# Reordered front, fills in the rounds, and a coupling load that waits for the gathers

### What does this kernel compute?

```python
# x: (8, 256, 512), cond: (8, 512), coupling: (512, 512), bias: (512,)
ix = (cond + 1) * 0.5 * 511                      # a place on the axis of 512
i0 = floor(ix); w1 = ix - i0
x = x + (1 - w1) * x[:, :, i0] + w1 * x[:, :, i0 + 1]     # indices clipped

def derivative(q, p, drive):
    dq = q - q**3 / 3 - p + drive + tanh(q) @ coupling.T + bias
    dp = 0.08 * (q + 0.7 - 0.8 * p)
    return dq, dp

q = p = cond
for t in range(256):                             # a Runge-Kutta step of 4 stages, DT = 0.01
    q, p = rk4_step(q, p, x[:, t])               # both clipped to +-20
    trace[:, t] = q
return x + trace
```

### What was edited?

Six things are done at once. (1) SyncE issues the two loads of the coupling only after GpSimd has issued its fourth gather. (2) VectorE's front is put in another order: the blends of the gathered rows stand between the small steps of the march, and the row index takes fewer operations. (3) The clipped fp16 copy of the coupling, made by VectorE in eight pieces in rounds 1 and 2, is made in four pieces: two ahead of the rounds, one in round 0, and the last by GpSimd. (4) The running sums inside a cell, built by TensorE with `nought` and `step_eye` in seven matmuls for each block, are built by GpSimd in seven chained operations into `bridge`, and TensorE adds them with one matmul for each block. (5) The reference point is that of round 1 and no longer of round 2, its sums are split over the ends of rounds 1 and 2, the drive's part of `sums` is laid at the end of round 0, and both halves of p are filled in round 3. (6) In the loop, an add of `mean` is folded into the constant of `cubic`, and the first two adds of y stand after `begin_brief`.

```diff
-REFERENCE = 2
+REFERENCE = 1
+OWN_LAST = scaled(MEAN_SHARE + REACH[3])
...
@@ sync
             sp.dma_start(eye[:], identity).then_inc(eye_loaded, 16)
+            sp.wait_ge(gather_asked, 1)
             for b, cs in sets:
                 sp.dma_start(coup[:, cs], coupling[:, cs]).then_inc(coup_loaded[b], 16)
@@ scalar
                 if r == REFERENCE:
                     a.activation(tanh_ref[:], pair[:, :, 1:], ACT.Tanh, scale=0.5).then_inc(tanh_ref_ready, 1)
-                    act.wait_ge(ref_summed, 1)
-                    a.activation(sums_ref[:], of_ref, ACT.Copy).then_inc(ref_ready, 1)
+            act.wait_ge(ref_summed, 1)
+            a.activation(sums_ref[:], of_ref, ACT.Copy).then_inc(ref_ready, 1)
@@ tensor
                 if r == 0:
                     drive_of_cells(NC - 1)
+                    for h in range(NB):
+                        base_of_drive(h)
+                elif r == 1:
                     pe.wait_ge(fill_eyes_ready, 1)
-                    bridge(0, range(L - 1))
-                elif r == 1:
+                    pe.wait_ge(bridged, L - 1)
                     pe.wait_ge(less_sum_ready, 1)
-                    shares(filled[0], less_sum[:, 0], False)
-                    bridge(1, range(2))
-                elif r == 2:
-                    bridge(1, range(2, L - 1))
-                    shares(filled[1], less_sum[:, 1], False)
+                    for h in range(NB):
+                        t.matmul(filled[h], step_eye[:], bridge[:, :, steps(h)], start=True, stop=False)
+                        shares(filled[h], less_sum[:, h], False)
                     pe.wait_ge(tanh_ref_ready, 1)
...
+                    reference_sums(range(1))
+                elif r == 2:
+                    reference_sums(range(1, NC)).then_inc(ref_summed, 1)
                 else:
...
                     fill_p(0)
+                    pe.wait_ge(ref_ready, 1)
+                    fill_p(1)
             pe.wait_ge(q_part_ready, 1)
             for h in range(NB):
                 shares(filled[h], q_part[:, h], True).then_inc(fill_ready, 1)
-            pe.wait_ge(ref_ready, 1)
-            base(0)
-            fill_p(1)
-            base(1)
+            for h in range(NB):
+                base_of_reference(h)
+            pe.wait_ge(sweep_eyes_ready, 1)
@@ gpsimd
             for c in range(NC):
                 g.indirect_dma_start(...).then_inc(gathered[c], 16)
+                if c == ASKED_FIRST:
+                    pool.sem_inc(gather_asked, 1)
...
-            scaled_eye(eye_half, 1.0)
+            scaled_eye(eye_half, 1.0).then_inc(bump_eyes_ready, 1)
+
+            pool.wait_ge(drive_half_ready, NC)
+            g.tensor_copy(in_cell[:, :, :, 1], drive_half[:, :, eighths(0)]).then_inc(bridged, 1)
+            for j in range(2, L):
+                pool.wait_ge(bridged, j - 1)
+                g.tensor_tensor(in_cell[:, :, :, j], in_cell[:, :, :, j - 1], drive_half[:, :, eighths(j - 1)], ALU.add).then_inc(bridged, 1)
+
             scaled_eye(minus_eye, -1.0)
...
             scaled_eye(p_rest_eye, P_REST).then_inc(sweep_eyes_ready, 1)
+            pool.wait_ge(coup_loaded[1], 16)
+            g.tensor_scalar(coup_half[:, NC - 1], coup[:, NC - 1], -HALF_MAX, HALF_MAX, ALU.max, ALU.min).then_inc(half_ready, 1)
             scaled_eye(eye_brief, 1.0)
@@ vector, the rounds
+            couple_in_half(0)
+            couple_in_half(1)
             for r in range(ROUNDS_ON_PATH):
...
-                    else:
-                        for i in range(4 * (r - 1), 4 * r):
-                            j, part_of = i // 2, slice((i % 2) * N // 2, (i % 2 + 1) * N // 2)
-                            dve.wait_ge(coup_loaded[j // 2], 16)
-                            v.tensor_scalar(coup_half[:, j, part_of], coup[:, j, part_of], -HALF_MAX, HALF_MAX, ALU.max, ALU.min).then_inc(half_ready, 1)
...
                     axpy(known_part[:], sums_w[0], STEP, bend[:]).then_inc(known_part_ready, 1)
+                    couple_in_half(2)
@@ vector, the loop
                 if k == 3:
                     dve.wait_ge(mean_ready[h], 1)
-                    v.tensor_tensor(mean[:, h], mean[:, h], here, ALU.add).then_inc(mean_ready[h], 1)
-                    dve.wait_ge(mean_ready[h], 2)
...
-                dve.wait_ge(plain_drive_ready, NC)
-                for b, cs in sets:
-                    v.tensor_tensor(y[:, cs], plain_drive[:, cs], change[:, cs, 1:], ALU.add).then_inc(y_begun, 1)
                 feel(1)
...
                 axpy(begin_brief[:], cell_step[:], 1.0 / CELL, cell_change[1][:, :, :CELLS]).then_inc(steps_ready, 1)
+                dve.wait_ge(plain_drive_ready, NC)
+                for b, cs in sets:
+                    v.tensor_tensor(y[:, cs], plain_drive[:, cs], change[:, cs, 1:], ALU.add).then_inc(y_begun, 1)
```

More of the change, by code:

```diff
@@ L93 @@
 P_REST = sum(a - b for a, b in zip(P_ON_Q, P_HALF))
-WARM_UP, WARM_CHANGE = 24, 8
+WARM_UP = 24
+ASKED_FIRST = 3
 SWEEP_BOUND = 8e-2
@@ L134, in program @@
         start, bias_in = small_t[:, :NC], small_t[:, NC:]
-        place, beyond, upper, lower, bias_t, minus_bias, p_start, still = (sb(n, [P, NC]) for n in (
-            "place", "beyond", "upper", "lower", "bias_t", "minus_bias", "p_start", "still"))
-        row, near_row = (sb(n, [P, NC], I32) for n in ("row", "near_row"))
+        place, upper, lower, bias_t, minus_bias, p_start, still = (sb(n, [P, NC]) for n in (
+            "place", "upper", "lower", "bias_t", "minus_bias", "p_start", "still"))
+        row = sb("row", [P, NC], I32)
         eye, minus_eye, p_kept_eye = (sb(n, [P, P]) for n in ("eye", "minus_eye", "p_kept_eye"))
@@ L143, in program @@
         share_eye = [sb(f"share_eye{i}", [P, P], BF16) for i in range(4)]
-        eighth_eye, p_eye, step_eye, nought, eye_half = (sb(n, [P, P], FP16) for n in (
-            "eighth_eye", "p_eye", "step_eye", "nought", "eye_half"))
+        eighth_eye, p_eye, step_eye, eye_half = (sb(n, [P, P], FP16) for n in (
+            "eighth_eye", "p_eye", "step_eye", "eye_half"))
         lean_eye = [sb(f"lean_eye{j}", [P, P], FP16) for j in range(L)]
@@ L155, in program @@
         drive, plain_drive = (sb(n, [P, NC, T]) for n in ("drive", "plain_drive"))
-        drive_half = sb("drive_half", [P, NC, T], FP16)
+        drive_half, bridge = (sb(n, [P, NC, T], FP16) for n in ("drive_half", "bridge"))
         own_sum = sb("own_sum", [P, NC, MARCH])
@@ L232, in program @@
             "own_ready", "own_summed", "drive_ready", "drive_half_ready", "push_ready", "pull_ready", "at_ready", "legs_ready", "ramped"))
-        brief_ready, half_ready, lean_eyes_ready, p_eye_ready, fill_eyes_ready, sweep_eyes_ready, share_eyes_ready = (sem(n) for n in (
-            "brief_ready", "half_ready", "lean_eyes_ready", "p_eye_ready", "fill_eyes_ready", "sweep_eyes_ready", "share_eyes_ready"))
+        brief_ready, half_ready, lean_eyes_ready, p_eye_ready, fill_eyes_ready, bump_eyes_ready, sweep_eyes_ready, share_eyes_ready = (sem(n) for n in (
+            "brief_ready", "half_ready", "lean_eyes_ready", "p_eye_ready", "fill_eyes_ready", "bump_eyes_ready", "sweep_eyes_ready", "share_eyes_ready"))
         consts_set, p_begun, y_stored, y_free = (sem(n) for n in ("consts_set", "p_begun", "y_stored", "y_free"))
+        gather_asked, bridged = (sem(n) for n in ("gather_asked", "bridged"))
         act_go, pe_go, sp_go = (sem(n) for n in ("act_go", "pe_go", "sp_go"))
@@ L486, in drive_of_cells @@
                 m.then_inc(cells_driven, 1)
[L488 to L494, removed]
             def shares(to, steps_of, last):
@@ L518, in fill_p, with base_of_drive, base_of_reference, reference_sums @@
                 m.then_inc(p_fill_ready, 1)
-            def base(h):
+            def base_of_drive(h):
                 t.matmul(sums[h], eye[:], drive[:, :, steps(h)], start=True, stop=False)
+            def base_of_reference(h):
                 t.matmul(in_cells(sums[h], 0), eye[:], held(sums_ref[:, :, h * KB:(h + 1) * KB].unsqueeze(3), NC, KB, L), start=False, stop=False)
+            def reference_sums(chunks):
+                for c in chunks:
+                    for j in range(NC):
+                        m = t.matmul(of_ref[:, c], coup[:, j, P * c:P * (c + 1)], tanh_ref[:, j], start=c == j == 0, stop=c == j == NC - 1)
+                return m
             pe.wait_ge(eye_loaded, 16)
@@ L565, in _ @@
                     pe.wait_ge(p_bump_ready, 1)
-                    pe.wait_ge(sweep_eyes_ready, 1)
+                    pe.wait_ge(bump_eyes_ready, 1)
                     fill_p(0)
+                    pe.wait_ge(ref_ready, 1)
+                    fill_p(1)
             pe.wait_ge(q_part_ready, 1)
@@ L596, in _ @@
                         if k == 0 and h == 0:
-                            pe.wait_ge(half_ready, NC * SETS)
+                            pe.wait_ge(half_ready, NC)
                         pe.wait_ge(shift_ready[h], k + 1)
@@ L617, in _ @@
```

(62 more changed lines are left out.)

### What does the profiler show before the change?

How to read it: one execution, slowest core, us unless ns; L and a number is a source line. 1 busy time by engine, 2 the same in 40 slices (tenths; PEclk the granted TensorE clock), 3 DMA queues, 4 the chain that set the end, 5 groups by cost and what they waited for, 6 DMA issues and landing times. The chain is left out here.

```text
span 85.1 us, 1533 instructions; the slowest of 8 cores (81.3 to 85.1 us)
## 1 busy us (share of the span) xinstructions
PE 63.6 (75%) x522; PEld 42.6 (50%) x522; DVE 56.9 (67%) x151; ACT 35.5 (42%) x89; POOL 26.1 (31%) x81
## 2 busy tenths in 40 slices
PE   4999000899937987999989999997871999552930
PEld 4998000895626973654637466553441347330410
DVE  0707869806999918260068855999999999887350
ACT  6008949601606024050593996998700000920000
POOL 7378989989899940000000000000000000000000
PEclk9999965555999995559999999999999579985555
DMA  0489981000000000000000000000000000000033
GB/s 2 9 218 387 270 310 73 0 8 4 0 0 0 8 0 0 0 0 0 0 4 0 0 8 0 0 0 0 0 0 0 0 8 0 4 0 0 0 123 123
DMA packets 1480, 3.31 MB, mean 39 GB/s; under 512 B 320, under 2 KB 448, under 8 KB 1472
## 3 DMA queue, kind: packets, MB, share of 16 engines
q1 hardware_dynamic: 1152, 2.17, 8.9%
q0 software_dynamic: 320, 1.05, 3.8%
HBM read 2.69 MB, written 0.52 MB: 38 GB/s over the span
## 5 line engine op out<-in xcount | busy, mean ns | idle before, releaser
L601 PEld LDWEIGHTS bank<-shift,coup_half 128*128 128x128 f16 x128 | 7.4, 98 | 4.8 <-DVE shift L867 2.5
L601 PE MATMUL bank<-shift,coup_half 128*128 128x128 f16 x128 | 8.5, 219 | 1.0 <-DVE shift L867 0.4
L475 PE MATMUL bank<-ones 128*128 128x128 f32 x48 | 7.2, 322 | 1.2 <-POOL ones L670 1.2
L483 PE MATMUL bank<-drive_half,eighth_eye 128*128 128x32 f16 x32 | 2.6, 239 | 6.9 <-ACT drive_half L362 6.9
L475 PEld LDWEIGHTS bank<-ones 128*128 128x128 f32 x48 | 7.0, 236 | 1.2 <-POOL ones L670 1.2
L521 PE MATMUL bank<-drive,eye 128*128 128x512 f32 x8 | 5.8, 812 | 2.4 <-DVE q_end L724 2.4
L454 ACT ACTIVATE norm_tmp<-change 128x1024 f32<-128x1024 f32 x1 | 1.1, 1057 | 11.2 <-DVE change L927 11.2
L483 PEld LDWEIGHTS bank<-drive_half,eighth_eye 128*128 128x128 f16 x32 | 2.2, 127 | 7.0 <-issue 7.0
L522 PE MATMUL bank<-sums_ref,eye 128*128 128x512 f32 x8 | 5.0, 709 | 0.0
L422 ACT ACTIVATE tanh_q<-point 128x512 f32<-128x512 f32 x6 | 3.7, 622 | 2.4 <-DVE point L898 1.3
L683 POOL DMA_INDIRECT near_rows<-table,row x4 | 4.0, 1000 | 2.4 <-DVE row L736 1.6
(11 more groups left out here) (217 smaller groups left out, 167.5 us busy)
## 6 DMA issues: line engine op xcount, KB each, us to landing
coup<-coupling SPq DMA_DIRECT2D x2, 512.0 KB, 9.5
x_t<-x SPq DMA_DIRECT2D x2, 256.0 KB
out<-y SPq DMA_DIRECT2D x2, 256.0 KB, 2.0
eye<-identity SPq DMA_DIRECT2D x1, 64.0 KB
near_rows<-table,row POOLq DMA_INDIRECT x4, 7.6
small_t<-small SPq DMA_DIRECT2D x1, 4.0 KB, 1.7
```

Source lines behind the costliest of these rows:

```text
L475: t.matmul(unread, ones[:], ones[:], start=True, stop=True)
L483: t.matmul(of_drive[:, c], eighth_eye[:], drive_half[:, c, eighths(j)], start=c == j == 0, stop=c == NC - 1 and j == L - 1)
L601: m = t.matmul(into[:, c], coup_half[:, j, P * c:P * (c + 1)], shift[:, h, j], start=False, stop=c == j == NC - 1, skip_group_check=k > 0)
```

### How long did it take before?

| | |
|---|---|
| measured time, median of 3 | 86.64 us (86.64 to 87.84) |
| the profiled execution's own time | 86.86 us |
| its span on the slowest core (core 7) | 85.1 us; all cores 81.3 to 85.1 us |
| granted TensorE clock of core 7 | 0.827; the other cores 0.862 to 0.896 |
| busy: TensorE, VectorE, ScalarE, GpSimd | 75%, 67%, 42%, 31% of the span |
| first tanh_q of the loop | 42.62 us |
| coupling: its two DMAs issued | 2.6 and 3.1 us |
| the four gathers issued | 3.6 to 8.4 us |

### What was predicted before the run?

GpSimd's last memset was to bound the loop's start. Gains of 1.3 us there, 1.2 from mean and 0.65 from y, together 3.15, less 0.8 for TensorE's clock: 86.64 - 3.15 + 0.8 = 84.3 us, range 82.2 to 86.8.

### Did it help?

The kernel now needs 4.0% more time.

The changed kernel takes 90.41 us (90.26 to 90.48) where the kernel before took 86.64 us beside it: the ratio is 1.0399, with a 95% interval of 1.0308 to 1.0489. It is slower by 3.8 us. The forecast was 84.3 us, in a range of 82.2 to 86.8. A time in us is the median of all runs of a kernel, while a ratio compares fast runs alone, since in some executions the cores of one die run slower.

The account below looks back on a forecast made before the run.

Parts of the forecast that it names:

- which engine becomes the limit: Entry to the main loop: the limit moves to GpSimd, whose last memset (tally) lets ScalarE, TensorE and SyncE in.
- when GpSimd is done: GpSimd's list ahead of the loop: 17.5 + 4.2 + 17.05 + 2.1 = 40.9 us, tanh_q at 41.3, a gain of 1.3 us.
- The first term: GpSimd's list before the loop: its wait for four drive_half ends at about 17.5 us.
- The second term: GpSimd's list before the loop: seven chained 128x128 operations, estimated from minus_eye's 0.53 us, take 4.2 us with waits.
- The last term: Between GpSimd's last memset and tanh_q: entering the loop takes 0.4 us.
- how early the loop could open without the gate: Start of the main loop: with the fills moved and no other limit, it could start near 37 us.
- the rival: Before and early in the loop: GpSimd's operations cost twice, half clock for 5 us; 88.2 us; slower by over 2% had 0.09.
- the loop's own edits: Main loop: two adds of mean go, 1.2 us; two adds of y move under TensorE's spread, 0.65 us.
- TensorE's clock: TensorE ahead of the loop: idle some 3 to 4 us, so a lower granted clock early in the loop; 0.8 us charged.
- the coupling's start: Load of the coupling: asked for after the fourth gather at 8.4 us instead of 2.6, coup_brief about 0.8 us later.

### Why was the prediction wrong?

**The main cause of the outcome** is that the change put a wait for all of drive_half, and seven chained operations, into the middle of GpSimd's list of constants, while the end of that list is what lets ScalarE, TensorE and SyncE into the main loop: it is the loop's gate. The last memset moved from 30.7 to 43.0 us in the mean of the cores; q was filled at 40.5 us, and the first tanh of the loop started 1.4 us behind the memset, at 44.4 us. With the same work and only the signal, with its three memsets, given ahead of that wait, the kernel took 84.40 us for 90.41. With the chained operations given back to TensorE, and the drive's matmuls moved to the end of the fills for it, it took 85.12 us.

**Right: which engine becomes the limit.** The prediction said that the loop would open when GpSimd's last memset is done and not when q is filled. That held on all eight cores.

**Wrong: when GpSimd is done.** This is the step that failed. The prediction had tanh_q, the first tanh of the loop, at 41.3 us on the slowest core, and it came at 45.30 us. The 4.0 us are made up of these terms, on that core:

| term, us | predicted | measured |
|---|---|---|
| four drive_half ready, GpSimd goes on | 17.5 | 19.92 |
| seven chained operations | 4.2 | 6.05 |
| from minus_eye to the last memset, with the quarter of the coupling | 19.15 | 17.92 |
| from the last memset to tanh_q | 0.4 | 1.41 |
| tanh_q | 41.3 | 45.30 |

- The first term failed because the front was read as waiting for the coupling. The second half of the march was put behind the first blend, so ScalarE waited 3.02 us for pair, the first rough path that the march ends in, before it could begin the round's work and then drive_half. With VectorE's old order put back (the whole march and pair ahead of the blends), tanh_pair came at 14.57 us for 17.40 and the last drive_half ended at 17.93 us for 19.86 on the same core. That alone gave 1.2 us (89.19 us), since the gate swallowed the rest; with the signal early as well the kernel took 81.84 us, which is 2.6 us less than with the early signal alone.
- The second term was sized from a contiguous scaling of 0.53 us. On columns 8 elements apart in fp16 the copy took 0.76 us and an add 0.78 us, with 0.07 us between them. The Trainium skill, in "GPSIMD Engine Reference", section "Engine selection", puts operations with two inputs at about half of VectorE's speed and those with one near line rate. The trace does not bear out the second half: the copy, with one input, was as slow as the adds, and clipping a 128x512 quarter of the coupling, with one input and contiguous columns, took 1.92 us on GpSimd and 0.46 us on VectorE. Whether the first half holds, no run here shows, as none has these adds on VectorE.
- The last term was taken from ScalarE's 0.38 us between its work on p and the loop. There the signal had long been given. When the wait for it is what ends, it is 1.40 or 1.41 us on every core.

**Wrong: how early the loop could open without the gate.** The prediction said that the fills of q and p, moved into the rounds, would allow near 37 us. With only the signal given early it opened at 39.82 us in the mean and at 41.12 us on the slowest core, because of the late pair. With VectorE's old order as well it opened at 36.79 us in the mean and 37.90 us on the slowest core, so the moved fills can bring about what was forecast for them, but not behind the new front.

**Hidden: the other cores.** The prediction compared its 41.3 us with 42.62 us of core 7, the slowest. In the mean of the cores tanh_q came at 40.56 us before, and on five of the eight ahead of 41.3. A forecast gain of 1.3 us on the slowest core was thus a loss on most of the others, and left little room: the gate that came, at 41.3 to 43.9 us, set every core's start.

**Wrong: the sum of the rival.** The way to be not faster that the prediction named, chained operations at twice their estimate and half clock at the loop's start, was priced at 88.2 us. Twice 4.2 us would have put tanh_q at 45.5 us, which is 2.9 us later than before and not 1.0, and its sum would have been 90.1 us. Even that would have been near the measured 90.41 us by luck: the operations took 6.05 us and not 8.4, and the late drive_half stood in for the difference.

**Wrong in size: the loop's own edits.** They were booked with 1.85 us: 1.2 for an add of mean in each block, 0.65 for moving the adds of y. Done alone in the kernel before they gave 1.2 us (85.48 for 86.65 us): 1.0 us from the adds of mean and 0.3 us from the adds of y. The adds of y had filled time in which VectorE would have waited for TensorE: 0.81 us of wait stands there now.

**Right in kind, wrong in size: TensorE's clock.** The prediction charged 0.8 us for idle time of TensorE ahead of the loop. TensorE was idle for 3 us there, the granted clock was 0.66 in the loop's first 5 us, and the first 16 shift products took 1.87 us, for 1.05 us with the early signal. From tanh_q to the end of the span it took 43.01 us in the mean with the late gate and 41.53 us with the early one: 1.5 us. Of these, 1.1 us are there by the end of the first stage, where VectorE's second `point` starts 5.76 us behind tanh_q for 4.69. The other 0.4 us lie late in the loop, on four of the eight cores: core 3 had a clock of 0.50 from 70 to 75.5 us and TensorE held up the chain, while the kernel with the early signal had 1.00 in that stage. Why the clock falls in that stage in one kernel and not in the other was not taken apart.

**Wrong: the coupling's start.** The prediction had it asked for after the fourth gather, at 8.4 us. It was asked for at 3.50 us, while GpSimd worked on its gathers until 8.15 us. An increment that follows a gather in GpSimd's program did not wait for the gather to be worked off. The Trainium skill says in "GPSIMD Engine Reference", section "Instruction dispatch", that completion of an instruction gates whoever waits on its own semaphore and does not hold back the next instruction of that engine. The trace agrees: this increment was a separate instruction, tied to no gather, and SyncE passed at 3.50 us. So the wait did not do what the change was named for. It delayed the coupling by 0.9 us, and without it the first gather landed 1.0 us earlier in the mean (11.85 us for 12.88) and the kernel took 89.72 us, too close to 90.41 for the times alone to tell. The order of landing did change: with the wait x was there 0.4 us earlier in the mean (5.73 us for 6.13 before the change), and the gathers and the coupling came later. Why a later coupling should make gathers land later was not found out.

### What carries over to other kernels?

Before work is put into the list of an otherwise idle engine, look for the signal at the end of that list and ask who waits for it: a gate that had 10 us of slack can become the limit of every core. A signal belongs right behind the last thing that it stands for, and not behind the whole list. Keep work that needs no load ahead of the first wait for a load, as one wait in an in-order engine holds up all that follows, and compare a new limit with all cores and not with the slowest one alone. When a gate is taken away, look for the next one: with this gate gone, one core already waited for the same engine's sums and for its quarter of the coupling.

### What did the runs show of the hardware?

- An increment that GpSimd issues as an instruction of its own behind indirect DMAs takes effect long before they are worked off: SyncE passed its wait at 3.50 us, while the gathers were worked on from 3.34 to 8.15 us.
- GpSimd is slow on spread-out fp16 columns: the memset of 128x128 contiguous fp16 took 0.20 us before the change, and that of 128x128 elements 8 apart, in its place, took 0.66 us; an add on such columns took 0.78 us.
- The same clipping of 128x512 fp32 into fp16, with one input and contiguous, took 1.92 us on GpSimd and 0.46 us on VectorE.
- Entering the loop costs 1.40 us from the memset whose signal opens it to ScalarE's first tanh, to 0.01 us the same on the eight cores of three kernels with the late signal, and 0.38 us from the engine's own last work where the signal came long before. What the further 1.0 us consist of stays open.
